# The experts' tiles of a mixture-of-experts kernel: transposes in groups of six and four, two down quarters carried into the next tile, rows gathered one tile ahead

## The diff under test

Per tile, TensorE's list becomes up 0, down 2 and 3 of the tile before, up 1, up 2, six transposes (quarters 0 and 1, then the next tile's rows), up 3, down 0 and 1, four transposes (quarters 2 and 3). The lists of ScalarE and VectorE follow it, and the weight units stand at other places in them. On GpSimd the gather is called for one tile further ahead, behind the scatter and two weight units.

```diff
@@ -577,18 +577,25 @@
                                         in_=y_sb[:], in_offset=None, compute_op=ALU.add).then_inc(scattered, 16)
 
             def tile(j, e, par, nth=None, first=False, more=False):
-                pool.wait_ge(xg_t, j + 1)
-                gather(j + 1)
+                units = units_of(nth, e, more)
+                for n, u in units[:1]:
+                    prep_lo_unit(pool, nc.gpsimd, n, u, 1 - par, wT)
                 if not first:
                     scatter(j - 1, j)
-                for n, u in units_of(nth, e, more):
+                for n, u in units[1:2]:
                     prep_lo_unit(pool, nc.gpsimd, n, u, 1 - par, wT)
+                pool.wait_ge(xg_t, j + 2)
+                gather(j + 2)
+                for n, u in units[2:]:
+                    prep_lo_unit(pool, nc.gpsimd, n, u, 1 - par, wT)
 
             gather_rows(slot_row[:, 0:1])
+            pool.wait_ge(xg_t, 1)
+            gather(1)
             experts(pool, tile)
             n_tiles = pool.value_load(tile_bound[0:1, E:E + 1], min_val=TILES_MIN, max_val=TILES_MAX)
             scatter(n_tiles - 1, n_tiles)
-            pool.wait_ge(gathered, n_tiles * 16 + 16)
+            pool.wait_ge(gathered, n_tiles * 16 + 32)
             pool.wait_ge(scattered, n_tiles * 16 + 16)
 
 
@@ -710,22 +717,26 @@
                         prep_hi_unit(n, u, 1 - par, wT)
                         break
 
+                if not first:
+                    hidden_hi(j - 1, 2)
+                    hidden_hi(j - 1, 3)
                 silu(j, 0)
                 unit()
                 unit()
+                unit()
                 silu(j, 1)
+                unit()
+                silu(j, 2)
                 hidden_hi(j, 0)
-                silu(j, 2)
-                unit()
                 hidden_hi(j, 1)
-                hidden_hi(j, 2)
                 silu(j, 3)
                 tokens_hi(j + 1)
-                hidden_hi(j, 3)
-                unit()
 
             tokens_hi(0)
             experts(act, tile, packed=True)
+            n_tiles = act.value_load(tile_bound[0:1, E:E + 1], min_val=TILES_MIN, max_val=TILES_MAX)
+            hidden_hi(n_tiles - 1, 2)
+            hidden_hi(n_tiles - 1, 3)
 
 
         @block.vector
@@ -968,6 +979,7 @@
 
             dve.sem_inc(hid_ready, 2)
             dve.sem_inc(hT_lo_ready, 2)
+            dve.sem_inc(hT_hi_ready, NQ)
             dve.sem_inc(y_ready, 1)
 
             def tokens_lo(j):
@@ -980,8 +992,9 @@
                 dve.wait_ge(hid_t, j * NQ + q + 1)
                 nc.vector.tensor_tensor(hid[q % 2][:], UP[q % 2][:, QW:2 * QW], gated[q % 2][:], ALU.mult).then_inc(hid_ready, 1)
 
-            def hidden_lo(j, q):
-                dve.wait_ge(hT_hi_ready, j * NQ + q + 1)
+            def hidden_lo(j, q, late=0):
+
+                dve.wait_ge(hT_hi_ready, j * NQ + q + 1 + NQ - late)
                 nc.vector.tensor_tensor(hT_lo[q][:], HT[q % 2][:, 0:QW].rearrange("p (c t) -> p c t", c=QC),
                                         hT_hi[q][:].bitcast(F32), ALU.subtract).then_inc(hT_lo_ready, 1)
 
@@ -1013,21 +1026,22 @@
                         prep_unit(n, u, e + 1)
                         break
 
-                unit()
+                if not first:
+                    hidden_lo(j, 2, late=NQ)
+                    hidden_lo(j, 3, late=NQ)
                 unit()
                 hidden(j, 0)
+                unit()
                 if not first:
                     weighted(j)
                 unit()
                 hidden(j, 1)
+                unit()
+                hidden(j, 2)
                 hidden_lo(j, 0)
-                hidden(j, 2)
-                unit()
                 hidden_lo(j, 1)
-                hidden_lo(j, 2)
                 hidden(j, 3)
                 tokens_lo(j + 1)
-                hidden_lo(j, 3)
 
             tokens_lo(0)
             dve.wait_ge(gates_mm, 1)
@@ -1036,7 +1050,10 @@
             ch.link(nc.vector.tensor_tensor(slot_gate[:], GB[:, 2 * TCOLS:3 * TCOLS], slot_gate[:], ALU.add))
             first_lo(10, UNITS)
             experts(dve, tile)
-            weighted(dve.value_load(tile_bound[0:1, E:E + 1], min_val=TILES_MIN, max_val=TILES_MAX))
+            n_tiles = dve.value_load(tile_bound[0:1, E:E + 1], min_val=TILES_MIN, max_val=TILES_MAX)
+            hidden_lo(n_tiles, 2, late=NQ)
+            hidden_lo(n_tiles, 3, late=NQ)
+            weighted(n_tiles)
 
 
         @block.tensor
@@ -1283,28 +1300,31 @@
                 up(j, 0, 0, par)
                 up(j, 0, 1, par)
                 if not first:
-                    down(j - 1, NQ - 1, 1 - par if nth == 0 else par)
+                    before = 1 - par if nth == 0 else par
+                    down(j - 1, 2, before)
+                    down(j - 1, 3, before)
                 up(j, 1, 0, par)
                 up(j, 1, 1, par)
+                up(j, 2, 0, par)
+                up(j, 2, 1, par)
                 if first:
                     pe.wait_ge(prep_lo, UNITS)
                 hidden_t(j, 0)
-                up(j, 2, 0, par)
-                up(j, 2, 1, par)
                 hidden_t(j, 1)
+                tokens(j + 1)
+                up(j, 3, 0, par)
+                up(j, 3, 1, par)
                 down(j, 0, par)
-                up(j, 3, 0, par)
+                down(j, 1, par)
                 hidden_t(j, 2)
-                up(j, 3, 1, par)
-                tokens(j + 1)
-                down(j, 1, par)
-                down(j, 2, par)
                 hidden_t(j, 3)
 
             tokens(0)
             keep_warm(WARM_SPLIT)
             experts(pe, tile, packed=True, prep=False)
-            down(pe.value_load(tile_bound[0:1, E:E + 1], min_val=TILES_MIN, max_val=TILES_MAX) - 1, NQ - 1, 1)
+            n_tiles = pe.value_load(tile_bound[0:1, E:E + 1], min_val=TILES_MIN, max_val=TILES_MAX)
+            down(n_tiles - 1, 2, 1)
+            down(n_tiles - 1, 3, 1)
 
 
 # ---- launch: one core; inputs and outputs as the reference has them ----
```

## The computation

```python
x = x + conv(_ln_c(x), ...)                  # attention along rows and columns, 2048 tokens of 256
xt = _ln_t(x).reshape(-1, 256)
probs = softmax(xt @ gate_w.T)               # 8 experts
weights, idx = top_k(probs, 2); weights /= weights.sum(-1)
x1 = silu(einsum('ti,eoi->teo', xt, w1))     # per expert 256 -> 1024
x3 = einsum('ti,eoi->teo', xt, w3)
outs = einsum('teo,eio->tei', x1 * x3, w2)   # 1024 -> 256
x = x + sum over the two chosen experts of outs * weight
```

## Where the time went without the edit

| what | before |
|---|---|
| time, median of three runs | 500.49 us (499.85 to 500.94) |
| the profiled execution's own time | 499.01 us |
| its span | 497.2 us |
| TensorE matmuls busy | 453.1 us, 91% of the span |
| idle of TensorE from 190 to 496 us, matmul line, put down to issue | 3.5 us in 6 places |
| the same, put down to VectorE `hT_lo` | 0.9 us, once |
| VectorE, ScalarE, GpSimd busy | 60%, 42%, 56% |
| mean of one `gated`, `hid`, `hT_lo` | 384, 418, 415 ns |
| a `y_sb` in a tile that prepares weights | 0.47 us |
| weight transposes on VectorE (`wT`) in the tiles | 84 |

### One profiled run, no edit

How to read it: one execution, slowest core, us unless ns; L and a number is a source line. 1 busy time by engine, 2 the same in 40 slices (tenths; PEclk the granted TensorE clock), 3 DMA queues, 4 the chain that set the end, 5 groups by cost and what they waited for, 6 DMA issues and landing times.

```text
span 497.2 us, 10141 instructions
## 1 busy us (share of the span) xinstructions
PE 453.1 (91%) x2867; PEld 400.4 (81%) x2868; DVE 297.1 (60%) x796; ACT 209.7 (42%) x560; POOL 276.2 (56%) x321
## 2 busy tenths in 40 slices
PE   5997999873899999999999999999999999999990
PEld 4897889863788888888888888888888888888880
DVE  3788999778566376466437643764664376444440
ACT  1244646641155355355425533553554255423320
POOL 7286675401158667757735773687577367723221
PEclk9798999887799999999999999999999999999996
DMA  7801111169056557558515651565575101211210
GB/s 226 313 2 50 60 63 63 65 133 165 21 95 127 109 95 117 117 88 134 115 35 96 117 116 32 95 117 116 92 128 113 34 11 32 32 32 22 32 21 11
DMA packets 81287, 42.75 MB, mean 86 GB/s; under 512 B 60808, under 2 KB 79120, under 8 KB 81008
## 3 DMA queue, kind: packets, MB, share of 16 engines
q1 hardware_dynamic: 73728, 32.64, 30.5%
q0 software_dynamic: 7088, 9.84, 11.6%
q10 hardware_dynamic: 448, 0.01, 0.1%
HBM read 33.30 MB, written 9.18 MB: 85 GB/s over the span
## 4 chain that ended last, share of the span: by engine, by line
PE 77%; DVE 13%; issue 3%; ACT 2%; DMA 2%; POOL 1%; SPq 0%; DVEq 0%; POOLq 0%
PE bank L1049 66%; PE bank L1046 11%; DMA wo_sb<-in_L_conv_Wo_dram 2%; DVE s_col L828 1%; DVE st L738 1%; DVE prob L864 1%; ACT p_col L638 1%; DVE prob L860 1%; ACT p_row L640 1%; DVE s_neg L839 1%; DVE x_sb L846 1%; DVE s_top L838 1%; DVE pT_lo L808 1%; DVE v_lo L877 1%; DVE lanes1h L949 1%
## 5 line engine op out<-in xcount | busy, mean ns | idle before, releaser
L1049 PE MATMUL bank<-w_hi,xgT_hi 128*128 128x512 f32 x288 | 122.6, 426 | 4.2 <-issue 4.1
L1049 PE MATMUL bank<-w_lo,xgT_hi 128*128 128x512 f32 x288 | 114.0, 396 | 0.0
L1049 PE MATMUL bank<-w_hi,xgT_lo 128*128 128x512 f32 x288 | 113.5, 394 | 0.0
L981 DVE TENSOR_TENSOR hid<-bank,gated 128x256 f32<-128x256 f32 x144 | 60.1, 418 | 79.4 <-ACT gated L698 79.3
L698 ACT ACTIVATE gated<-bank 128x256 f32<-128x256 f32 x144 | 55.3, 384 | 114.5 <-PE bank L1049 114.1
L985 DVE TENSOR_TENSOR hT_lo<-bank,hT_hi 128x256 fp32r<-128x256 f32 x144 | 59.8, 415 | 66.9 <-ACT hT_hi L702 66.9
L576 POOL DMA_INDIRECT out_dram<-y_sb,scatter_idx x36 | 58.0, 1612 | 74.4 <-DVE y_sb L992 56.1
L1049 PE MATMUL bank<-w2T_hi,hT_hi 128*128 128x256 f32 x288 | 87.0, 302 | 0.9 <-DVE hT_lo L985 0.9
L702 ACT ACTIVATE hT_hi<-bank 128x256 fp32r<-128x256 f32 x144 | 54.9, 381 | 75.5 <-PE bank L1046 75.5
L391 POOL TENSOR_TENSOR w_lo<-wT,w_hi 128x512 fp32r<-128x512 f32 x56 | 78.4, 1719 | 10.8 <-ACT w_hi L680 10.8
L1049 PE MATMUL bank<-w2T_lo,hT_hi 128*128 128x256 f32 x288 | 81.0, 281 | 0.0
(11 more groups left out here) (213 smaller groups left out, 730.5 us busy)
## 6 DMA issues: line engine op xcount, KB each, us to landing
raw<-in_L_ffn_w_dram SPq DMA_DIRECT2D x84, 256.0 KB, 5.2
raw<-in_L_ffn_w_dram SPq DMA_DIRECT2D x3, 1024.0 KB, 12.6
out_dram<-x_sb SPq DMA_DIRECT2D x8, 256.0 KB, 2.1
normed_tokens<-xn SPq DMA_DIRECT2D x8, 256.0 KB, 2.2
x_sb<-in_x_dram SPq DMA_DIRECT2D x2, 512.0 KB, 7.0
x_sb<-in_x_dram SPq DMA_DIRECT2D x1, 1024.0 KB, 11.2
xg<-normed_tokens,gather_idx POOLq DMA_INDIRECT x36
out_dram<-y_sb,scatter_idx POOLq DMA_INDIRECT x36, 3.9
```

Source lines behind the costliest of these rows:

```text
L981: nc.vector.tensor_tensor(hid[q % 2][:], UP[q % 2][:, QW:2 * QW], gated[q % 2][:], ALU.mult).then_inc(hid_ready, 1)
L1049: return nc.tensor.matmul(ps, lhsT, rhs, start=start, stop=stop)
```

## A guess before measuring

TensorE was taken to bound the tiles; grouping gives under 1 us, while down 0 waits 0.2 to 0.3 us in each of 21 weight-preparing tiles, 4 to 6 us in all: 504 us, range 499 to 509 us.

## Timing with the edit

New time over old: 1.0238, so slower.

The changed kernel takes 512.29 us (median of four runs, 511.32 to 513.78) against 500.17 us (499.10 to 500.94) of the kernel before on the same chip: a ratio of 1.0238, 95% interval 1.0209 to 1.0266, or 12.1 us more. The profiled execution took 511.69 us, its span is 509.9 us (497.2 before).

The account below looks back on a forecast made before the run.

Parts of the forecast that it names:

- grouping the transposes saves nothing: TensorE's transposes: five switches become two, giving at most some hundredths of a microsecond per tile, under 1 us over 36 tiles.
- a switch between transposes and matmuls is free: On TensorE, a switch seems to cost nothing: each transpose costs 0.11 us, in a pair or a run of eight.
- The rival: TensorE's transposes pay 0.08 us for each of three switches saved, 9 us over 36 tiles: 492 us; chance of faster 0.14.
- where the loss lies, and by which chain: In 21 weight-preparing tiles, down 0 waits for the chain from `y_sb` through two units to `hT_lo` 0: 4 to 6 us.
- It gave the gather no cost: GpSimd's gather was early enough before the change, so no loss was counted for it.
- some 0.25 us to begin, 4.8 us of chain, against 4.8 us of TensorE: In weight-preparing tiles, start plus chain to `hT_lo` 0 against TensorE's three ups and six transposes: wait 0.2 to 0.3 us.
- The start of 0.25 us: In weight-preparing tiles, some 0.25 us to begin, added to the chain from `y_sb` to `hT_lo` 0.
- 0.3 us off the summed durations: The chain from `y_sb` to `hT_lo` 0 sums to 5.1 us, but takes about 4.8 us as neighbours overlap.

## Review

### Why the direction was right and the size wrong

The forecast was 504 us, with a range of 499 to 509 us; 512.29 us were measured.

**The main cause.** The kernel became 12.1 us slower because in the 21 tiles that prepare the next expert's weights two weight units were placed so that SiLU 1 and SiLU 2 wait for them in turn. ScalarE copies the third unit before SiLU 1, VectorE transposes that unit only behind `y_sb` (the weighted rows of the tile before), and the fourth unit stands in the same way between `hid` 1 and SiLU 2. That makes a serial chain of 4.98 us from `y_sb` through `hT_lo` 0 to the first `down` of the tile, which waits for it: these tiles grew from 9.48 and 9.59 us to 10.13 us, while the tiles without units stayed as they were, 9.58 and 9.57 us. With the fourth unit alone moved behind the rest, the kernel took 502.85 us in place of 512.29 us and the tiles 9.53 to 9.56 us; with the third alone put ahead of `y_sb`, 503.81 us and 9.65 to 9.69 us. Against the 499.71 us that the kernel before took beside these two, 3.1 and 4.1 us of the loss are left: cutting the chain at either place gives most of it back.

The trace shows the mechanism directly: up 1 made way for up 2 at 329.82 us, and ScalarE, idle for 0.62 us until the late unit came at 329.99 us, copied that first, so that SiLU 1 started only at 330.52 us. The Trainium skill says in "PSUM — Partial Sum Buffer", section "Engine vs sequencer instructions", that the queues of ScalarE, VectorE and GpSimd are strict first-in, first-out; these 0.70 us agree, against 0.20 us with the third unit ahead of `y_sb`.

**Right: grouping the transposes saves nothing.** The prediction read from the matmul starts that a switch between transposes and matmuls is free. With the waits removed, the same grouped order ran at 9.53 and 9.56 us a tile against 9.48 and 9.59 us before. The ten transposes of a tile took 1.15 us in two groups, and 1.10 us in five pairs. The rival, that each switch saved gives back 0.08 us and the kernel takes 492 us, fell.

**Right: where the loss lies, and by which chain.** The prediction named the tiles with units, `y_sb`, both units and `hT_lo` 0. It gave the gather no cost, and GpSimd's old order put back alone left the kernel at 513.49 us. Quite harmless the gather is not, for with the fourth unit moved three late gathers held TensorE for some 1.4 us together.

**Wrong: the length of the wait.** The step that failed is the sum "some 0.25 us to begin, 4.8 us of chain, against 4.8 us of TensorE", a wait of 0.2 to 0.3 us a tile, 4 to 6 us in all, and 504 us. Measured in one tile, TensorE has 4.84 us of work from the first matmul of up 1, at 328.46 us, to 333.30 us, where `down` was due (the six transposes in it took 0.72 us and not 0.66). The chain begins with `y_sb` 0.39 us after up 1, at 328.85 us, and takes 4.98 us to the first matmul of `down`, at 333.83 us: 0.39 + 4.98 - 4.84 = 0.53 us. Two terms made the difference. The start of 0.25 us, which no row shown with the prediction holds, was 0.14 us too small. And I took 0.3 us off the summed durations for overlapping neighbours, where only 0.15 us came off 5.13 us; the last hand-over, from `hT_lo` to TensorE, alone took 0.55 us from start to start, 0.13 us more than the 0.42 us of `hT_lo` that I counted. A third term was missing: behind the wait the first matmul of `down` held its place for 0.20 us in place of 0.12 us. The 0.61 us so lost, times 21, is 12.8 us; the spans differ by 12.7 us. That this comes out so close is partly luck, as the tile is one of an even expert, which grew by 0.65 us, and the tiles of odd experts grew by 0.54 us. A wait is the small difference of two long paths, here 5.37 and 4.84 us, so an error of 6% in one of them doubled it.

**Still open.** With the fourth unit moved, 3.1 us over the kernel before are left between the medians (a ratio of 1.0068). In the one execution with a trace, the fastest, 1.6 us of span are left, and three late gathers account for some 1.4 us of them; what the slower executions lost was not isolated, and no kernel tried the old GpSimd order together with the moved unit.

### What to carry to other kernels

Where background work is slotted between the steps of a pipeline, follow each slot through all in-order engines: a unit transposed behind a late result on one engine and copied ahead of an early step on another ties the two together, and two such ties in a row make one chain. Compare that chain, measured from start to start with every hand-over, with what the bottleneck engine has to do meanwhile, and keep more than some tenths of a microsecond of slack, since the wait is paid in every tile. Before regrouping the instructions of a saturated engine, look in the trace for what a switch costs: here it showed nothing to gain, and nothing was gained.

### What the runs showed of the hardware

- A transpose of 128 by 128 in 32 bits costs TensorE about 0.11 us in pairs, in fours (0.44 us) and in an unbroken run of eight; the six in a row with two of another source took 0.71 us, 0.05 us more than six times that. I had expected six to cost no more than that.
- A repeating gap need not mean that buffers are short. The Trainium skill says in "Perfetto Trace Analysis", section "Optimization Strategy", that consistent bubbles can mean that SBUF or PSUM is too small for the next tile. Here the same gap, 0.33 to 0.37 us in the profile's rows, came back in 21 tiles, and it was gone from all of them when one unit was moved, with the buffers as they were.
- With the fourth unit moved, one gather of rows was issued at 200.07 us, and the transpose that needs its rows started at 206.99 us, behind the transfer, while the page of the changed kernel has a median of 2.9 us from issue to landing. It happened three times. Four weight loads of 256 KB had been issued 1.2 to 1.3 us ahead of each of these gathers (2.4 us ahead in such tiles of the changed kernel), but the same stood 1.2 us ahead of two gathers that came in time, so these loads are a suspect and not the shown cause.
